# Lower tiles of a graph kernel's matrix by crossbar transpose in place of TensorE

## The chip, the cores and the metric

The kernel runs on one core of a Trainium2 chip. The metric is the device time of one execution in microseconds; lower is better. Engines are named as in the profile: PE is TensorE, DVE VectorE, ACT ScalarE, POOL GpSimd, SP the engine that issues the DMAs.

## The reference

```python
h = relu(layernorm(x))                     # x: (8, 1024, 512) float32
z_l, z_g, v = h @ W_lang.T, h @ W_grav.T, h @ W_V.T
zn  = z_l / max(norm(z_l), 1e-8)
A_l = max(zn @ zn.T, 0) * not_eye          # symmetric, 1024 x 1024
A_g = exp(-d2 / (2 sigma^2)) * not_eye     # d2 = |z_g[n] - z_g[m]|^2
K_l, K_g = [A * adj / max(rowsum(A * adj), 1e-8) for A in (A_l, A_g)]
K   = sigmoid(gate) * K_l + (1 - sigmoid(gate)) * K_g
out = x + (K @ v) @ W_O.T
```

Each of the 8 batch items does this by itself. A_l and A_g are symmetric; the adjacency is not.

## The kernel before, in words

**Tiles.** A batch has T = 8 row tiles of 128. L and G (0 and 1) name the two halves, A_l and A_g. Every product runs on float16 pairs, a high and a low part, in three passes. `W_V` and `W_O` are multiplied once at the start, so that one aggregation a row gives the output.

**A's halves.** Since A is symmetric, PE computes only the tiles on and above the diagonal, in row order ("diag" and 20 "off" pieces of up to 4 tiles), into the ring of four PSUM banks. DVE's `finish` writes them as float32 into `tri`, and ACT's `exp_row(i)` takes G's row i through the exponential. The tiles below the diagonal of row i are the transposes of tiles (j, i), j < i. Before, `raws(m, i)` has PE transpose them from `tri` into the banks of `raw_bank`, and `mask` reads them there.

**A row of K.** On DVE, `mask(b, i, m, last)` multiplies a row of A with the adjacency row, the lower part from `raw_bank` and the rest from `tri`, and adds up the row sums; after G, five short operations end with `wr`, the two factors of the row (called wr(i) below). ACT's `scale_language(i)` scales the L row, DVE's `combine(i)` adds the G row, ACT's `high_row(i)` and DVE's `low_row(i)` split K into the two float16 parts in `kn_of[i % 2]`. SP's `transposes(i)` sends them through the DMA crossbar into `KT_of[i % 3]`, and PE's `aggregate(i)` (24 matmuls) multiplies with v. DVE adds x in `xr` and SP stores it.

**Stages and orders.** The order of each engine is written out by hand, and each executes its own list in order; semaphores do the rest. A batch goes through diag, v (with the next batch's layer norm and split of h on the other engines), the off pieces, and then the z stage: steps s = 0 to 8, in each of which PE computes two z products of the *next* batch and the aggregation of row s - 1, while DVE masks row s + 2. The last batch (`last`) has no next one and has an order of its own, with a lead of 3 rows. In the off stage, tables (`MASK_AT`, `SCALE_AT`, `COMBINE_AT`, `SPLIT0_AT`) say behind which off piece a step of rows 0 and 1 comes.

**Adjacency.** Two buffers in `adjm`. `load_adj(i)` on SP waits for wr(i - 2); POOL's `clear_diagonal(i)` zeroes the diagonal and releases `mask(i, L)`.

```python
for s in range(T + 1):                       # PE, z stage
    if s < T:
        z_next(2 * s)
        if s + ahead < T: raws(L, s + ahead)
    for k in z_behind(s): z_next(k)
    if s + ahead < T: raws(G, s + ahead)
    if s > 0: aggregate(s - 1)
```

Of the kernel before, what the change touches and what calls it, by code (L numbers as in the profile page):

```python
# [30 lines left out]
I32 = mybir.dt.int32  # L31
ALU = mybir.AluOpType
# [3 lines left out]
P = 128  # L36
# [12 lines left out]
def gnn_kernel(nc, x, adj, w_lang, w_grav, w_v, w_o, gate_logit, log_sigma, out):  # L49
# [6 lines left out]
    ROW_AT = [sum(T - r for r in range(i)) for i in range(T + 1)]  # L56
# [71 lines left out]
    MASK_AT = {5: (0, L), 7: (0, G), 9: (1, L), 11: (1, G)}  # L128
    SCALE_AT = {8: 0, 12: 1}
# [5 lines left out]
    KT_DMA = 2 * 16  # L135
# [4 lines left out]
    with ExitStack() as ctx:  # L140
# [9 lines left out]
        colT_bank = kv_bank  # L150

# [9 lines left out]
        tri = sb("tri", [P, 2, ROW_AT[T] * P])  # L161
# [77 lines left out]
        corner_done, exp_ready = sem("corner_done"), sem("exp_ready")  # L239
        raw_full, raw_masked = sem("raw_full"), sem("raw_masked")  # L240
# [15 lines left out]
        def kt_landed(b, i):  # L256

            return KT_DMA * nth(len(range(i % KN, T, KN)), b, i // KN)

        def adj_turn(b, i):  # L260

            return (b * T + i) % AB, (b * T + i) // AB + 1

# [49 lines left out]
        def product_bank(i, last):  # L313

            return raw_bank[2] if last and i % 2 == 1 else kv_bank

        def tri_at(m, i, j, n):

            at = (ROW_AT[i] + j - i) * P
            return tri[:, m, at:at + n * P]  # L320
# [29 lines left out]
        def _(sp):  # L350
# [47 lines left out]
            def batch(b, last):  # L398
# [9 lines left out]
                def transposes(i):  # L408

                    for part, split in ((HI, k_hi), (LO, k_split)):  # L410
# [12 lines left out]

                for i in range(AB, 2 * AB):
                    load_adj(b, i)
                lag = KN if last else 2
                for s in range(T + lag):

                    if s >= lag:
# [4 lines left out]
                    if s < T:  # L434
                        transposes(s)
                    if s >= lag:
# [12 lines left out]
        def _(pool):  # L449
# [55 lines left out]

            def batch(b, last):
                pool.wait_ge(sq_ready, nth(1, b, 0))
                nc.gpsimd.tensor_tensor(nrm[:, :], sq[:, L, :], half_pos[:, :], ALU.pow).then_inc(nrm_ready, 1)
                if not last:
                    steps[0] = 0  # L510
                    for i in range(T):
                        layernorm(b + 1, i)
                for i in range(AB, T if last else T + AB):
                    clear_diagonal(b, i)
# [7 lines left out]
        def _(act):  # L522
# [55 lines left out]
            def batch(b, last):  # L578
# [10 lines left out]
                for kind, k in order(last)[DG:]:  # L589
# [19 lines left out]
                    if kind == "off" and ends_row(k):  # L609
                        exp_row(b, off_pieces[k][1])  # L610
                    if kind == "off" and k in SCALE_AT:
# [6 lines left out]
                for s in range(T + 1):  # L618

                    if s < T and not last:  # L620
                        if s > 0:
                            high_row(b, last, s)
# [3 lines left out]
                    for k in z_behind(s):  # L626
                        if not last:
                            high("z", b + 1, k, where["z", k][0])
                    if s + ahead < T:
                        scale_language(b, s + ahead)  # L630

            def high_row(b, last, i):
# [7 lines left out]
                nc.scalar.activation(kn_of[i % 2][:, HI, :], masked(L, i), ACT.Copy).then_inc(k_hi, 1)  # L640

# [20 lines left out]
        def _(dve):  # L662
# [100 lines left out]
            def mask(b, i, m, last):  # L763
# [8 lines left out]
                scalar, op = ((0.0, ALU.max), (1.0, ALU.min))[m]  # L772
# [351 lines left out]
```

## Time and profile before

| what | value |
|---|---|
| time, median of 3 runs | 1313.92 us (1311.89 to 1313.98) |
| time of the profiled execution | 1311.93 us |
| span of the profiled execution | 1310.2 us |
| TensorE clock granted | 1.00 throughout |
| busy share PE, DVE, ACT, POOL | 98%, 61%, 33%, 12% |
| DMA queue's share of 16 engines | 41.6% |

The span goes from the first to the last instruction of the profile. Busy shares are means over stages with different loads; what counts for a change is which engine others wait for in the stage where it is made. Of the 8 batches the rows below show mostly the third, from 393 to 552 us. The starts of matmuls are exact, their ends are modelled and run into the next start.

### The profile page before, as it was taken

What the parts mean: (1) busy time and instruction counts of PE and PEld (TensorE: products, weight loads), DVE (VectorE), ACT (ScalarE), POOL (GpSimd) and SP (SyncE); (2) the same over time, 40 slices, a digit from 0 to 9 for tenths busy, and PEclk for the clock granted to TensorE, in tenths of its full rate; (3) what the DMA queues carried; (4) which work ended last, traced back from release to release, by engine and by line L of the source; (5) the groups of instructions that cost most, each with busy time, mean ns of one, the idle gap of its engine ahead of it and who ended that gap; (6) DMA issues with size and microseconds to landing.
All of it is one profiled execution on the core that took longest, in us unless ns stands there. A gap on an engine that the chain in (4) does not pass through costs nothing.

```text
span 1310.2 us, 20390 instructions
## 1 busy us (share of the span) xinstructions
PE 1290.2 (98%) x7995; PEld 709.1 (54%) x7995; DVE 802.4 (61%) x2134; ACT 431.5 (33%) x703; POOL 160.6 (12%) x409
## 2 busy tenths in 40 slices
PE   7999999999999999999999999999999999999998
PEld 4465554655546555555556465564554655546554
DVE  5456774467735676366862677536775367743685
ACT  4334331343214332152331533215332253322231
POOL 4112010210002101030000300112010120100000
PEclk9999999999999999999999999999999999999999
DMA  6015265334644345442554415534264243651147
GB/s 241 1 34 110 67 155 127 90 81 94 154 106 114 65 109 133 113 113 49 136 136 115 97 49 135 139 97 97 57 158 124 82 99 79 145 129 33 49 105 185
DMA packets 233599, 137.65 MB, mean 105 GB/s; under 512 B 198688, under 2 KB 198688, under 8 KB 233504
## 3 DMA queue, kind: packets, MB, share of 16 engines
q1 hardware_dynamic: 233504, 136.36, 41.6%
q8 instruction: 63, 1.03, 0.3%
q14 instruction: 32, 0.26, 0.1%
HBM read 71.30 MB, written 16.78 MB: 67 GB/s over the span
## 4 chain that ended last, share of the span: by engine, by line
PE 85%; DVE 6%; ACT 3%; POOL 2%; issue 2%; DMA 1%; POOLq 0%; SPq 0%; DVEq 0%
PE bank L933 57%; PE bank L1077 23%; PE bank L920 4%; DVE v L676 1%; ACT KT L530 1%; DVE stats L690 1%; POOL ln L476 1%; PE bank L979 1%; DVE kn L682 1%; ACT v L525 1%; DVE mask_g L811 1%; POOL ln L479 0%; ACT tri L585 0%; DMA tri<-in_L_gnn_W_O_dram 0%; POOL ln L478 0%
## 5 line engine op out<-in xcount | busy, mean ns | idle before, releaser
L933 PE MATMUL bank<-zT 128*128 128x128 f16 (+3 forms) x3456 | 381.2, 272 | 0.0
L933 PE MATMUL bank<-hT,W 128*128 128x512 f16 x1536 | 349.1, 379 | 0.0
L933 PEld LDWEIGHTS bank<-zT 128*128 128x128 f16 x3456 | 258.5, 98 | 119.9
L1077 PE MATMUL bank<-v,KT 128*128 128x512 f16 x1152 | 256.1, 379 | 0.0
L933 PEld LDWEIGHTS bank<-hT,W 128*128 128x128 f16 x1536 | 150.0, 98 | 168.5 <-issue 0.6
L1077 PEld LDWEIGHTS bank<-v,KT 128*128 128x128 f16 x1152 | 112.7, 98 | 128.9 <-issue 0.2
L933 PE MATMUL bank<-W,hT 128*128 128x512 f16 x768 | 170.4, 379 | 3.8 <-ACT rows L604 3.8
L525 ACT ACTIVATE zT<-bank 128x512 f16<-128x512 f32 x128 | 75.2, 593 | 293.3 <-PE bank L933 293.3
L676 DVE TENSOR_TENSOR zT<-bank,zT 128x512 f16<-128x512 f32 x128 | 88.2, 689 | 123.3 <-ACT zT L525 123.2
L839 DVE SCALAR_TENSOR_TENSOR tri<-bank,col,rows 128x512 f32<-128x512 f32 (+3 forms) x160 | 93.6, 589 | 78.2 <-PE bank L933 77.0
L500 POOL TENSOR_SCALAR_AFFINE_SELECT adjm<-adjm 128x128 f32<-128x128 f32 x64 | 49.8, 779 | 721.7 <-DMA adjm<-in_adj_dram 721.7
L644 ACT ACTIVATE mask_l<-mask_l,wr 128x1024 f32<-128x1024 f32 x64 | 73.5, 1148 | 169.3 <-DVE wr L791 169.3
L933 PEld LDWEIGHTS bank<-W,hT 128*128 128x128 f16 x768 | 73.5, 98 | 88.7 <-ACT rows L604 5.0
L796 DVE SCALAR_TENSOR_TENSOR mask_l<-mask_g,wr,mask_l 128x1024 f32<-128x1024 f32 x64 | 82.2, 1284 | 52.1 <-ACT mask_l L644 51.4
L653 ACT ACTIVATE tri<-tri,beta 128x1024 f32<-128x1024 f32 (+3 forms) x64 | 49.6, 775 | 189.3 <-DVE tri L839 189.2
L906 DVE SCALAR_TENSOR_TENSOR xr<-bank,vun,xr 128x512 f32<-128x512 f32 x64 | 47.9, 748 | 92.9 <-PE bank L1077 85.2
L1077 PE MATMUL bank<-v,rows 128*128 128x512 f16 x384 | 85.5, 379 | 1.1 <-DVE xr L906 1.1
L920 PE MATMUL bank<-ident,tri 128*128 128x128 f32 x496 | 72.9, 277 | 8.5 <-DMA tri<-in_L_gnn_W_O_dram 6.4
L920 PEld LDWEIGHTS bank<-ident,tri 128*128 128x128 f32 x496 | 61.8, 143 | 28.4 <-issue 6.7
L676 DVE TENSOR_TENSOR v<-bank,v 128x512 f16<-128x512 f32 x64 | 44.1, 690 | 49.0 <-ACT v L525 48.8
L530 ACT ACTIVATE KT<-KT,ln 128x512 f32<-128x512 f32 x56 | 45.5, 812 | 52.1 <-POOL ln L481 51.5
L1077 PEld LDWEIGHTS bank<-v,rows 128*128 128x128 f16 x384 | 37.5, 98 | 44.9 <-DVE xr L906 1.6
(102 smaller groups left out, 916.2 us busy)
## 6 DMA issues: line engine op xcount, KB each, us to landing
adjm<-in_adj_dram SPq DMA_DIRECT2D x64, 512.0 KB, 3.2
xr<-in_x_dram SPq DMA_DIRECT2D x64, 256.0 KB, 2.9
out_dram<-xr SPq DMA_DIRECT2D x64, 256.0 KB, 2.3
KT<-in_x_dram SPq DMA_DIRECT2D x56, 256.0 KB, 3.2
v<-in_x_dram SPq DMA_DIRECT2D x4, 512.0 KB, 12.0
tri<-in_L_gnn_W_O_dram SPq DMA_DIRECT2D x1, 1024.0 KB, 5.5
tri<-in_L_gnn_W_V_dram SPq DMA_DIRECT2D x1, 1024.0 KB, 8.2
tri<-in_L_gnn_W_lang_dram SPq DMA_DIRECT2D x1, 1024.0 KB, 11.2
```

The costliest lines, as they stand in the source:

```text
L500: nc.gpsimd.affine_select(out=d, in_=d, compare_op=ALU.not_equal, fill=0.0, base=0, pattern=[[-1, P]], channel_multiplier=1).then_inc(adj_ ...
L525: nc.scalar.activation(split_target(kind, k, HI), split_source(kind, where), ACT.Copy).then_inc(hi_ready[kind], 1)
L530: nc.scalar.activation(t, t, ACT.Relu, bias=ln[:, i, 3:4], scale=ln[:, i, 1:2]).then_inc(h_ready, 1)
L644: nc.scalar.activation(masked(L, i), masked(L, i), ACT.Copy, scale=wr[:, i % 2, L:L + 1]).then_inc(lscaled, 1)
L653: nc.scalar.activation(t, t, ACT.Exp, scale=beta[:, 0:1]).then_inc(exp_ready, 1)
L676: nc.vector.tensor_tensor(split_target(kind, k, LO), split_source(kind, where), split_target(kind, k, HI), ALU.subtract).then_inc(lo_ready ...
L796: nc.vector.scalar_tensor_tensor(masked(L, i), masked(G, i), wr[:, i % 2, G:G + 1], masked(L, i), ALU.mult, ALU.add).then_inc(k_ready, 1)
L839: return nc.vector.scalar_tensor_tensor(tri_at(m, i, j, n), src, col[:, m, i:i + 1], rows[:, m, j * P:(j + n) * P], op, op)
L906: nc.vector.scalar_tensor_tensor(xr[:, i % 2, :], product_bank(i, last)[:, :], vun[:, 0:1], xr[:, i % 2, :], ALU.mult, ALU.add).then_inc(o ...
L920: return nc.tensor.transpose(dst, src, ident[:, :])
L933: last = nc.tensor.matmul(dst, lhs(pl), rhs(pr), start=at == 0, stop=at == n - 1)
L1077: last = nc.tensor.matmul(product_bank(i, last_batch)[:, :], KT_of[i % KN][:, pl, j, :], v[:, pr, j, :], start=at == 0, stop=at == T * len ...
```

## The change

For all batches but the last, the lower tiles no longer come from PE.

- POOL's `split_planes(b, m, i)` copies tiles (0..i-1, i) of `tri` into `plane`, as two planes of 16-bit words (all low halfwords of the float32 values, then all high ones). The first four tiles go in one instruction, thanks to a new layout of `tri` (`tile_at`), the others in one each. It waits until the previous row's planes have been transposed, for off pieces (L) or the exponential (G). It stands ahead of `clear_diagonal(i)`.
- SP's `transpose_planes(m, i)` sends 2 i blocks of 128 x 128 through the crossbar into `planeT`. It stands in step s = i - 3 behind the K row's transpose and the store.
- ACT's `merge_planes(b, m, i)` interleaves the two planes again into the lower part of the row's mask buffer: 256 i elements of 2 bytes.
- `mask` then multiplies in place, in one instruction for the lower part.
- One crossbar transpose of 16 blocks per K row replaces two of 8; it waits for the low half. In SP's order it now stands ahead of the store.
- `high_row` and `low_row` of row s + 1 move to the end of step s, ahead of ACT's scaling and DVE's G mask of row s + 2.
- The banks of `raw_bank` serve as further banks for the aggregation: four in turn instead of one.

```diff
+            return T * i + j if i < T // 2 else T * T - (T + 1) * i + j
+    MERGE_AT = {6: (L, 1), 8: (G, 1), 14: (L, 2), 16: (G, 2)}
+        product_banks = {False: [kv_bank] + raw_bank[::-1], True: [kv_bank, raw_bank[2]]}
+        plane = sb("plane", [P, 2, 2 * (T - 1) * P], U16)
+        planeT = sb("planeT", [P, 2, 2 * (T - 1) * P], U16)
...
                 def transposes(i):
 
+                    if not last:
+                        sp.wait_ge(k_split, nth(T, b, i))
+                        sp.sem_inc(kt_begun, 1)
+                        sp.dma_start_transpose(KT_of[i % KN].rearrange("p a j n -> p (a j) n"),
+                                               kn_of[i % 2].rearrange("p a n -> p (a n)")).then_inc(kt_ready[i % KN], 16)
+                        return
...
+                def transpose_planes(m, i):
+
+                    if i > 1:
+                        sp.wait_ge(merged[m], nth(T - 1, b, i - 2))
+                    sp.wait_ge(planes_ready[m], nth(T - 1, b, i - 1))
+                    sp.sem_inc(plane_begun, 1)
+                    sp.dma_start_transpose(planeT[:, m, 0:2 * i * P].rearrange("p (c n) -> p c n", n=P),
+                                           plane[:, m, 0:2 * i * P]).then_inc(plane_landed[m], 16)
...
+            def split_planes(b, m, i):
+
+                if i > 1:
+                    pool.wait_ge(plane_landed[m], 16 * nth(T - 1, b, i - 2))
+                if m == L:
+                    pool.wait_ge(off_done, nth(OFF, b, off_piece(L, i - 1, i)))
+                else:
+                    pool.wait_ge(exp_ready, nth(T, b, i - 1))
+                for j, n, words in column(m, i):
+                    ins = nc.gpsimd.tensor_copy(planes_of(plane, m, i)[:, :, j:j + n, :], words)
+                ins.then_inc(planes_ready[m], 1)
...
+                if not last:
+                    for m in (L, G):
+                        split_planes(b, m, 1)
                 for i in range(AB, T if last else T + AB):
+                    if not last and i < T:
+                        for m in (L, G):
+                            split_planes(b, m, i)
                     clear_diagonal(b, i)
...
+            def merge_planes(b, m, i):
+
+                act.wait_ge(plane_landed[m], 16 * nth(T - 1, b, i - 1))
+                if m == L and i > 2:
+                    act.wait_ge(k_split, nth(T, b, i - 3))
+                if m == G and i > 1:
+                    act.wait_ge(k_ready, nth(T, b, i - 2))
+                nc.scalar.activation(halves(masked(m, i)[:, 0:i * P].bitcast(U16).rearrange("p (j f) -> p j f", j=i)),
+                                     planes_of(planeT, m, i), ACT.Copy).then_inc(merged[m], 1)
...
+                if i > 0 and not last:
+                    dve.wait_ge(merged[m], nth(T - 1, b, i - 1))
+                    nc.vector.scalar_tensor_tensor(masked(m, i)[:, 0:i * P], masked(m, i)[:, 0:i * P], scalar,
+                                                   row[:, 0:i * P], op, ALU.mult, accum_out=part[:, i, m, 0:1])
...
-                        if s + ahead < T:
+                        if s + ahead < T and last_batch:
                             raws(L, s + ahead)
```

PE in the z stage of a batch that is not the last, steps 3 and 4 (L920 and L1008 are the transposes, L933 and L1021 a z product of 12 matmuls or two, L1077 and L1165 an aggregation). Before:

```order
L933 MATMUL bank<-hT,W 128x512 x12
L920 MATMUL bank<-ident,tri 128x128 x5
L933 MATMUL bank<-hT,W 128x512 x12
L920 MATMUL bank<-ident,tri 128x128 x5
L1077 MATMUL bank<-v,rows 128x512 x24
L933 MATMUL bank<-hT,W 128x512 x12
L920 MATMUL bank<-ident,tri 128x128 x6
L933 MATMUL bank<-hT,W 128x512 x12
L920 MATMUL bank<-ident,tri 128x128 x6
L1077 MATMUL bank<-v,KT 128x512 x24
```

After:

```order
L1021 MATMUL bank<-hT,W 128x512 x24
L1165 MATMUL bank<-v,rows 128x512 x24
L1021 MATMUL bank<-hT,W 128x512 x24
L1165 MATMUL bank<-v,KT 128x512 x24
```

The transposes are gone, and nothing has come in their place.

ACT in the same stage. L644 and L728 are the scaling, L640 and L714 the high half of K, L525 and L594 the high half of a z product, L723 the merges. Before:

```order
L525 ACTIVATE zT<-bank 128x512 x2
L644 ACTIVATE mask_l<-mask_l,wr 128x1024
L640 ACTIVATE kn<-mask_l 128x1024
L525 ACTIVATE zT<-bank 128x512 x2
```

After:

```order
L594 ACTIVATE zT<-bank 128x512 x2
L714 ACTIVATE kn<-mask_l 128x1024
L728 ACTIVATE mask_l<-mask_l,wr 128x1024
L723 ACTIVATE mask_l<-planeT 128x2x896
L723 ACTIVATE mask_g<-planeT 128x2x896
L594 ACTIVATE zT<-bank 128x512 x2
```

The two merges of row 7 stand between the scaling of row 6 and the z product that DVE's next step begins with.

SP and POOL in step 4, after the change. SP:

```order
L441 DMA_TRANSPOSE KT<-kn 128x16x128
L395 DMA out_dram<-xr 128x512
L464 DMA_TRANSPOSE planeT<-plane 128x14x128 x2
L384 DMA xr<-in_x_dram 128x512
L419 DMA adjm<-in_adj_dram 128x1024
```

POOL, for row 7:

```order
L566 COPY plane<-tri 128x2x512
L566 COPY plane<-tri 128x2x128 x3
L566 COPY plane<-tri 128x2x512
L566 COPY plane<-tri 128x2x128 x3
L551 AFFINE_SELECT adjm<-adjm 128x128 x3
```

SP's plane transposes of row 7 are queued behind the K transpose of row 4 and the store of row 2, and POOL's eight copies stand ahead of the clearing of row 7.

## Rows read from the trace of the kernel before

**Rows 1.** Page, head and part 1: span, busy time and share of each engine.
```profile
span 1310.2 us, 20390 instructions
...
PE 1290.2 (98%) x7995; PEld 709.1 (54%) x7995; DVE 802.4 (61%) x2134; ACT 431.5 (33%) x703; POOL 160.6 (12%) x409
```

**Rows 2.** Timeline of PE, third batch: start, length, engine, line, output<-input, count.
```profile
393.06 10.88 PE L933 MATMUL bank<-zT 128*128 128x128 f16 x192
...
445.63 0.38 PE L920 MATMUL bank<-ident,tri 128*128 128x128 f32 x2
445.85 17.13 PE L933 MATMUL bank<-zT 128*128 128x128 f16 x132
462.82 2.75 PE L933 MATMUL bank<-hT,W 128*128 128x512 f16 x12
...
516.39 0.93 PE L920 MATMUL bank<-ident,tri 128*128 128x128 f32 x7
517.16 2.75 PE L933 MATMUL bank<-hT,W 128*128 128x512 f16 x12
...
538.64 5.34 PE L1077 MATMUL bank<-v,KT 128*128 128x512 f16 x24
543.82 2.75 PE L933 MATMUL bank<-hT,W 128*128 128x512 f16 x12
546.41 5.34 PE L1077 MATMUL bank<-v,KT 128*128 128x512 f16 x24
551.59 10.88 PE L933 MATMUL bank<-zT 128*128 128x128 f16 x192
```

**Rows 3.** Timeline of DVE, z stage: wr, combine, output and low half.
```profile
472.17 0.16 DVE L791 TENSOR_TENSOR wr<-deg,wk 128x2 f32<-128x2 f32 x1
473.55 1.28 DVE L796 SCALAR_TENSOR_TENSOR mask_l<-mask_g,wr,mask_l 128x1024 f32<-128x1024 f32 x1 [1.22 <-ACT mask_l L644]
...
480.24 0.16 DVE L791 TENSOR_TENSOR wr<-deg,wk 128x2 f32<-128x2 f32 x1
...
491.54 0.75 DVE L906 SCALAR_TENSOR_TENSOR xr<-bank,vun,xr 128x512 f32<-128x512 f32 x1
492.20 1.22 DVE L801 TENSOR_TENSOR rows<-mask_l,rows 128x1024 f16<-128x1024 f32 x1
```

**Rows 4.** Timeline of ACT, third batch: two exponentials and a high half.
```profile
436.09 1.15 ACT L653 ACTIVATE tri<-tri,beta 128x1024 f32<-128x1024 f32 x1 [3.42 <-DVE tri L839]
...
459.71 0.72 ACT L653 ACTIVATE tri<-tri,beta 128x512 f32<-128x512 f32 x1 [2.94 <-DVE tri L839]
...
482.43 0.57 ACT L525 ACTIVATE zT<-bank 128x512 f16<-128x512 f32 x1
```

**Rows 5.** Timeline of SP, z stage: time in which it issues DMAs.
```profile
463.87 2.61 SPq L413 DMA_TRANSPOSE KT<-kn  x2
...
483.59 0.34 SPq L367 DMA_DIRECT2D out_dram<-xr  x1
```

**Rows 6.** Windows: length, busy of PE, PEld, DVE, ACT, POOL, clock, DMA share, GB/s.
```profile
464.90:468.10 3.20, 3.20 (x18) 1.62 (x16) 3.17 (x9) 1.39 (x3) 0.00 (x0) 1.00 0.85 164
445.60:449.60 4.00, 4.00 (x36) 2.55 (x35) 3.11 (x10) 1.15 (x1) 0.29 (x1) 1.00 0.40 131
502.50:514.50 12.00, 12.00 (x64) 6.22 (x62) 8.15 (x23) 3.29 (x4) 1.12 (x1) 1.00 0.53 135
```

**Rows 7.** Timeline of POOL: memset and select at the start, selects of the adjacency.
```profile
29.93 1.80 POOL L489 MEMSET spread<- 128x2048 bf16 x1
...
36.54 2.00 POOL L492 TENSOR_SCALAR_AFFINE_SELECT spread<-spread 128x2048 bf16<-128x2048 bf16 x1 [0.50 <-POOL spread L492]
...
448.99 0.29 POOL L500 TENSOR_SCALAR_AFFINE_SELECT adjm<-adjm 128x128 f32<-128x128 f32 x1 [18.45 <-DMA adjm<-in_adj_dram]
...
492.35 1.22 POOL L500 TENSOR_SCALAR_AFFINE_SELECT adjm<-adjm 128x128 f32<-128x128 f32 x1 [7.50 <-DMA adjm<-in_adj_dram]
```

**Rows 8.** Timeline of DVE, start of the program.
```profile
30.63 1.18 DVE L715 COPY wide<-wmax 128x128 f32<-128x128 f32 x1
```

More of the change, by code:

```diff
@@ L31 @@
 I32 = mybir.dt.int32
+U16 = mybir.dt.uint16
 ALU = mybir.AluOpType
@@ L55, in gnn_kernel, with tile_at @@
     ZT = 2 * KC * HALF
-    ROW_AT = [sum(T - r for r in range(i)) for i in range(T + 1)]
+    TILES = T * (T + 1) // 2
+    def tile_at(i, j):
+        return T * i + j if i < T // 2 else T * T - (T + 1) * i + j
     off_pieces = []
@@ L313, in product_bank @@
         def product_bank(i, last):
-            return raw_bank[2] if last and i % 2 == 1 else kv_bank
+            return product_banks[last][i % len(product_banks[last])]
         def tri_at(m, i, j, n):
-            at = (ROW_AT[i] + j - i) * P
+            at = tile_at(i, j) * P
             return tri[:, m, at:at + n * P]
@@ L427, in batch @@
                 for s in range(T + lag):
-                    if s >= lag:
+                    if s >= lag and last:
                         store(b, s - lag)
@@ L435, in batch @@
                         transposes(s)
+                    if s >= lag and not last:
+                        store(b, s - lag)
+                    if not last and s + 3 < T:
+                        for m in (L, G):
+                            transpose_planes(m, s + 3)
                     if s >= lag:
@@ L512, in batch @@
                         layernorm(b + 1, i)
+                if not last:
+                    for m in (L, G):
+                        split_planes(b, m, 1)
                 for i in range(AB, T if last else T + AB):
+                    if not last and i < T:
+                        for m in (L, G):
+                            split_planes(b, m, i)
                     clear_diagonal(b, i)
@@ L610, in batch @@
                         exp_row(b, off_pieces[k][1])
+                    if kind == "off" and k in MERGE_AT and not last:
+                        merge_planes(b, *MERGE_AT[k])
                     if kind == "off" and k in SCALE_AT:
@@ L628, in batch @@
                             high("z", b + 1, k, where["z", k][0])
+                    if s + 1 < T and not last:
+                        high_row(b, last, s + 1)
                     if s + ahead < T:
                         scale_language(b, s + ahead)
+                    if s + 3 < T and not last:
+                        for m in (L, G):
+                            merge_planes(b, m, s + 3)
             def high_row(b, last, i):
@@ L897, in batch @@
                             low("z", b + 1, k, where["z", k][0])
+                    if s + 1 < T and not last:
+                        low_row(b, s + 1)
                     if s + ahead < T and not last:
@@ L1014, in raws @@
                             if before is not None:
-                                pe.wait_ge(raw_masked, nth(RAW, b, before))
+                                pe.wait_ge(raw_masked, before + 1)
                             if m == L:
@@ L1053, in batch @@
                         gram(m, i, j, n, bank_[:, 0:n * P]).then_inc(full["off"], 1)
-                        if k == RAW1_AT:
+                        if k == RAW1_AT and last_batch:
                             raws(L, 1)
@@ L1092, in batch @@
                         z_next(k)
-                    if s + ahead < T:
+                    if s + ahead < T and last_batch:
                         raws(G, s + ahead)
```

30 lines of the change are left out of this document (20 added, 10 removed).

## The prediction

> **What bounds the kernel now.** I read the page first. PE is busy for 1290.2 of 1310.2 us [rows 1], so time is gained only by taking work from PE, and lost only where the new path makes PE wait. The PE timeline of the third batch [rows 2] shows this stretch without a gap: a product of 12 matmuls every 2.59 us (543.82 to 546.41) and an aggregation of 24 every 5.18 us (538.64 to 543.82). The starts of the rows are to be read, since the length printed for a row overlaps the next. The transposes of the lower tiles stand between them: 7 tiles from 516.39 to 517.16, 2 tiles from 445.63 to 445.85, which is 0.11 us a tile either way. The other timelines tell how much room the followers have: DVE's chain for one row of K, from one wr to the next, takes 8.07 us (472.17 to 480.24) where it doesn't wait for PE [rows 3], and PE needs 2 x 2.59 + 5.18 = 10.36 us for the same step without transposes.
>
> **What leaves PE.** 56 tiles in each of the 7 batches that are not the last (28 for each half of A): 56 x 0.11 = 6.16 us a batch, 43.1 us in all. The last batch keeps its transposes. If nothing new makes PE wait, the profiled execution goes from 1311.93 to 1268.8 us. The median of before stands 1.99 us above that execution, so the sum against the median is 1313.92 - 43.1 = 1270.8, about 1271 us.
>
> **What has to stay hidden.** On PE the third batch would begin its z stage at 462.82 - 0.22 = 462.6. Aggregation i then starts at 473.0 + 10.36 i up to i = 5 (524.8), aggregation 6 at 532.6, the last at 540.3. Each needs its K row's crossbar transpose landed. That row goes through the following new costs, for row i.
>
> *ScalarE's merges.* Each writes 256 i elements. ScalarE's rows give 1.15 us at 1024 and 0.72 at 512 elements [rows 4], that is 0.84 ns an element and 0.29 fixed. One merge of row 3 is 0.94 us, of row 4 1.15, 5 1.37, 6 1.58, 7 1.80; all 14 of a batch are 16.1 us, on an engine that is busy for a third of the span. Below this I see no reason; above, a 2-byte element written every 4 bytes might cost twice the slope, which adds 0.64 to 1.5 us to one merge. I take the plain slope, since the rows at 1024 and 512 fit a line whatever the type.
>
> The merges stand in the chain. ScalarE runs them after the scaling of the previous row and ahead of the next z product's high half (0.57 us [rows 4]), which DVE needs before its mask. DVE's combine (1.20 us to the next start, [rows 3]) falls under the merges. So the chain from wr to wr is 8.07 - 1.20 + 0.57 + two merges = 7.44 + two merges: 9.3, 9.7, 10.2, 10.6 and 11.0 us for rows 3 to 7, 50.9 together. The split of row 1 now comes ahead of wr(2), so wr(2) is at 472.3 + 1.2 = 473.5, and wr(7) at 524.4. Against PE's 10.36 the chain loses little: it starts with a lead.
>
> *SP and the crossbar.* Two transposes of 8 blocks occupied SP for 2.61 us from 463.87 [rows 5] and had landed at 468.1, when the DMA share falls [rows 6]: 0.163 us of SP and 3.20 x 0.85 / 16 = 0.17 us of the 16 DMA engines a block. One transpose of 16 blocks should cost the same as two of 8; it begins 1.1 us later (it waits for the low half), and 3 us are free there. The planes add 112 blocks a batch: 18.3 us on SP, 19 on the DMA engines. For row 7 these are 28 blocks, 4.6 us of SP and 4.8 of DMA. DMA now carries 0.53 x 12.00 = 6.4 us in a row's time [rows 6]; with row 7's planes 11.2 in a period of 11.0, with row 6's 10.5 in 10.6. The queue is full for two rows, and no more. In SP's order a row's K transpose stands behind the adjacency load that waits for the next wr (a plain DMA such as the store takes 0.34 us of SP, [rows 5]). Transpose 6 is therefore issued at 524.7, lands 4.2 us later at 528.9, and PE wants it at 532.6: **3.7 us of slack**, the smallest I find behind the whole chain. Rows 2 to 5 have 4.7 to 5 by the same count and carry less accumulated lateness; row 7 has 6.
>
> *POOL's copies.* No row shows a copy on POOL. The nearest are the affine selects: 0.29 us at 128 elements, 2.00 at 2048 [rows 7], 0.89 ns an element with 0.18 fixed; the memset of 2048 elements (1.80) bounds it below. Row 7 has 3584 elements in 8 instructions: 3.2 + 1.4 = 4.6 us, row 6 3.8, row 5 3.0. From above, an affine select of 128 elements took 1.22 us at 492.35, while DVE's split ran from 492.20 to 493.42 [rows 3, 7]: 0.9 us more for each instruction at worst, and row 7 would be 12 us. POOL has the time from the landing of row 6's L planes to the issue of row 7's G planes. The first is at wr(4) + 9.3: SP comes to those planes at + 3.6, after DVE's combine and output (0.75 us, [rows 3]) have released the store ahead of them, and the DMA engines have an adjacency load (4.00 x 0.40 = 1.6 us, [rows 6]), a K row (2.7), a store (1.0, half of what is left of the 6.4) and 12 blocks (2.0) to move from + 1.9 on. The second is at wr(5) + 3.6 + 2.3, a period of 10.2 later, so + 16.1. That leaves 6.8 us. I take 4.6 and a sixth of the waits, about 6: it just fits. The clearing of the adjacency stands behind a copy and needs its row 13 us later, which is enough.
>
> *DVE against POOL.* That select ended with DVE's low_row, which reads two SBUF inputs. The reverse is seen once, in another form: DVE's copy of 128 x 128 elements at 30.63 took 1.18 us while POOL's memset ran from 29.93 to 31.73 [rows 7, 8]. By the Trainium skill, SBUF — State Buffer, "SBUF: two separate sides", whichever of a two-input DVE operation and a GpSimd instruction that reads SBUF starts first holds the shared ports for its whole length; the two rows agree, and the rule would have POOL's copies lengthen DVE's chain as well. DVE's four such operations of a row (two masks, the combine, the split) could each wait for one copy of 1024 elements (1.09 us): nothing to 4.4 us a row. The copies start when planes land, and much of them falls into ScalarE's merges, when DVE stands idle anyway. I take 0.5 us a row, 2.5 us over five rows, below the slack of 3.7. So no new wait of PE, and DVE gains nothing worth a number (its masks read the lower part in one piece instead of one or two).
>
> **The forecast** is therefore the whole 43.1 us, **1271 us**, chance 0.50, with its own range 1267 to 1277 (an execution's spread, and a stall of up to 0.8 us a batch).
>
> **Rival 1: the chain is late by more than the slack.** If DVE waits for one long copy in each of five rows, lateness is 5.5 us, PE stalls 5.5 - 3.7 = 1.8 us a batch: 12.6 us, 1284. If six of POOL's eight copies of row 7 also wait for DVE, they take 10.0 us, 3.2 more than is free, of which the margin at the merge (row 7's G planes land 1.4 us before ScalarE comes to them) takes 1.4: PE then stalls 3.6 us a batch, 25 us, 1296. For it speaks how little each margin is; against it that DVE idles under the merges. Chance 0.35, nearly all below 1302.
>
> **Rival 2, slower: POOL's copy costs twice the select.** At 1.8 ns an element row 7 takes 7.9 us, with half of the waits 11.6, row 6 9.3, row 5 7.2, against 6.8 free and the margin of 1.4. That is 3.4 + 1.1 = 4.5 us late; DVE, waiting for one copy of twice the length in rows 5 to 7 (2.0 us each), adds 6 to 7. Less the slack this is 7.1 us a batch, more than the 6.16 removed: 1271 + 7 x 7.1 = 1321. It decides once the lateness passes 3.7 + 6.16 = 9.9 us a batch, at about 1.7 ns an element. The rows speak for 0.89. Chance 0.09. The Trainium skill bears on it: GPSIMD Engine Reference, under the per-element model, gives about 1.8 cycles an element at 1.2 GHz as the best of an unrolled loop, but 1.03 where the port binds. The select's slope agrees with the second figure and not with the first.
>
> **Rival 3: planes cross slower than K rows.** At twice the 0.17 us a block, rows 5, 6 and 7 would need 13.2, 14.6 and 15.9 us of the DMA engines, 3.0, 4.0 and 4.9 more than their periods; less the slack PE would stall 8.2 us a batch: 1271 + 57 = 1328. That the K rows are blocks of the same kind on the same queue speaks against it. Chance 0.04. That the change doesn't do what it says I can set aside: PE's own order has no transpose left in the z stages of the seven batches, and these ran without a gap around them.
>
> **The numbers.** The cases: 1271 (0.50), 1277 to 1302 (0.35), slower (0.12, of Rivals 2 and 3 the part past their points), between (0.03). The range takes in the first and nearly all of the second: 1267 to 1302. A difference of 0.2% (2.6 us) is about what a measurement of this kernel can tell. Faster 0.86, same 0.02, slower 0.12.
>
> **What the profile after would show.** Right: PE busy near 1247 us; two diagonal blocks 152.4 us apart instead of 158.5; no gap ahead of aggregations 5 to 7; the merges on the line 0.29 + 0.84 ns an element; copies of 1024 elements near 1.1 us when alone; wr(7) some 51 to 53 us behind wr(2). Rival 1: PE waits for the crossbar ahead of aggregation 6 or 7, and two-input operations of DVE longer than before. Rival 2: copies of 1024 elements near 2 us, and ScalarE waiting for planes ahead of its last merges. Rival 3: long landings of the plane transposes with the DMA share at 1. The forecast fails if PE shows more than 1 us of waiting in each z stage.

## The result, and the profile after

The changed kernel takes 1298.51 us (median of 4 runs, 1296.08 to 1300.17), the kernel before beside it 1313.95 us (4 runs, 1311.89 to 1314.22): a ratio of 0.9884, with a 95% interval of 0.9866 to 0.9903. That is 15.4 us gained, of the 43 in the forecast. The profiled execution took 1298.19 us.

The head of its page, busy time, the chain's shares and the DMA queue, against [rows 1]:

```profile
span 1296.4 us, 19907 instructions
...
PE 1256.1 (97%) x7603; PEld 664.8 (51%) x7603; DVE 837.6 (65%) x2050; ACT 544.0 (42%) x801; POOL 281.3 (22%) x591
...
q1 hardware_dynamic: 335200, 162.05, 54.5%
...
PE 47%; DVE 26%; ACT 13%; issue 8%; DMA 4%; POOL 2%; SPq 0%; ACTq 0%; POOLq 0%; DVEq 0%
```

PE lost 392 matmuls and 34.1 us of work, but the span fell by 13.8 only: PE is busy for 1256.1 of 1296.4 us, where before it was for all but 20.0. DVE has 84 instructions fewer and 35 us more of busy time, twice the 17.5 us (2.5 us a batch) that the forecast gave to its waits.

PE's timeline of the third batch, against [rows 2]:

```profile
392.60 10.88 PE L1021 MATMUL bank<-zT 128*128 128x128 f16 x192
...
525.13 5.34 PE L1165 MATMUL bank<-v,rows 128*128 128x512 f16 x24
530.31 2.75 PE L1021 MATMUL bank<-hT,W 128*128 128x512 f16 x12
536.24 5.34 PE L1165 MATMUL bank<-v,KT 128*128 128x512 f16 x24 [3.18 <-DMA KT<-kn]
...
549.19 10.88 PE L1021 MATMUL bank<-zT 128*128 128x128 f16 x192
```

The batch takes 549.19 - 392.60 = 156.6 us. The first diagonal blocks of all eight batches start at 78.61, 235.50, 392.60, 549.19, 705.50, 860.22, 1016.80 and 1171.94: **156.19 us in the mean**, where it was 158.53 before and 152.4 in the forecast. Seven times the 2.34 us is 16.4 us gained. (The first batch starts 2.6 us later than in the profile of before. It doesn't follow the edits: of the kernels below some start it at 75.9 to 76.1 and some at 77.9 to 78.6. Why isn't shown.) The product ahead of aggregation 6 ends at about 532.9, and PE then waits for the transpose of K row 6. PE's waits for K transposes that the profile names KT<-kn (total, count, longest):

```profile
PE bank L1165 <- DMA KT<-kn: 19.4, 9, 3.2
```

Nine waits, 19.4 us, of which 0.4 is in the last batch. With 1.5 us in two waits for other rows' transposes the timeline has 20.5 us in the seven batches, 2.93 us a batch; 18.3 of it, 2.62 a batch, is ahead of aggregation 6. SP's timeline around it:

```profile
529.92 0.33 SPq L419 DMA_DIRECT2D adjm<-in_adj_dram  x1
530.37 3.55 SPq L441 DMA_TRANSPOSE KT<-kn  x1
...
537.17 2.77 SPq L441 DMA_TRANSPOSE KT<-rows  x1
```

The transpose is issued at 530.4, where the prediction had 524.7. It stands behind the adjacency load, which waits for wr(7), as predicted; wr(7) came at 529.74, which is 5.8 us later than forecast if both are counted from the start of the batch. So what was late is the chain, and PE waits for its last link.

Who made the chain late can be read on three engines. DVE, between mask and wr:

```profile
481.72 1.65 DVE L870 SCALAR_TENSOR_TENSOR mask_g<-tri,adjm 128x640 f32<-128x640 f32 x1
...
483.61 1.03 DVE L877 TENSOR_SCALAR deg<-deg 128x2 f32<-128x2 f32 x1
...
506.58 0.93 DVE L879 TENSOR_TENSOR wr<-deg,wk 128x2 f32<-128x2 f32 x1
...
529.33 0.17 DVE L877 TENSOR_SCALAR deg<-deg 128x2 f32<-128x2 f32 x1
```

POOL in the same stretch:

```profile
436.85 0.40 POOL L566 COPY plane<-tri 128x256 uint16<-128x256 uint16 x1 [5.55 <-ACT tri L737]
438.46 0.62 POOL L566 COPY plane<-tri 128x512 uint16<-128x512 uint16 x1 [1.21 <-DVE tri L927]
...
481.47 3.48 POOL L566 COPY plane<-tri 128x1024 uint16<-128x1024 uint16 x4 [3.21 <-DMA planeT<-plane]
...
506.46 5.08 POOL L566 COPY plane<-tri 128x1024 uint16<-128x1024 uint16 x8 [5.02 <-DMA planeT<-plane]
```

An operation of two elements takes 0.17 us alone (at 529.33, POOL idle) and 1.03 us at 483.61, where POOL's four copies run from 481.47 to 484.95. The RECIPROCAL and the TENSOR_REDUCE of two elements that stand beside it are not lengthened: 166 and 159 ns in the mean of the program, as in experiment 3 without the copies. The mask of 640 elements was issued at 481.72, while the first of them ran, and took 1.65 us. The copies themselves cost what was forecast: 0.40 us at 256 and 0.62 at 512 elements, 0.86 ns an element (0.89 taken), row 7's eight in 5.08 us here and up to 5.8 in other batches ("4.6 and a sixth of the waits", about 6). ACT, at the last merges:

```profile
518.46 1.15 ACT L728 ACTIVATE mask_l<-mask_l,wr 128x1024 f32<-128x1024 f32 x1 [4.30 <-DVE wr L879]
519.51 2.21 ACT L723 ACTIVATE mask_l<-planeT 128x1792 uint16<-128x1792 uint16 x1
521.60 2.18 ACT L723 ACTIVATE mask_g<-planeT 128x1792 uint16<-128x1792 uint16 x1
523.64 1.04 ACT L594 ACTIVATE zT<-bank 128x512 f16<-128x512 f32 x2
```

The merges are dearer than the 1.80 us of the forecast, and both stand between the scaling and the z product's high half that DVE needs next. In the z stages ACT never waits for planes (1.0 us in the whole program, all of it for row 1).

Windows of two stretches behind a wait of PE and of one in which row 7's planes cross (columns as in [rows 6]):

```profile
221.00:225.00 4.00, 3.82 (x12) 1.52 (x13) 0.61 (x2) 0.00 (x0) 0.00 (x0) 0.63 0.67 157
378.40:381.00 2.60, 2.60 (x7) 0.94 (x8) 0.30 (x1) 0.00 (x0) 0.00 (x0) 0.50 0.38 85
514.80:525.00 10.20, 10.20 (x48) 4.66 (x49) 6.20 (x14) 6.54 (x6) 0.29 (x1) 1.00 1.05 242
```

Row 7's planes fill the queue as forecast (share 1.05, 242 GB/s). After three waits (of 2.93, 3.23 and 2.04 us) PE went on at a granted clock of 0.50 (1.2 of 2.4 GHz) for 2 to 3 us. The aggregations behind them took 6.54, 6.46 and 6.86 us instead of 5.18, 4.3 us in all. **The shortfall is then accounted for but for 1.5 us**: it is 3.76 us a batch against the 152.43 of experiment 4, 26.3 in seven, of which 20.5 are waits and 4.3 the slower clock.

### The profile page after: what moved, and what is told of

Read it like the earlier page. It is cut to its first block, busy times and chain, and to the rows that moved or that the text cites. A ratio compares the mean times of both kernels' runs of the same rounds, so it can differ in the third digit from the quotient of the medians.

```text
span 1296.4 us, 19907 instructions
## 1 busy us (share of the span) xinstructions
PE 1256.1 (97%) x7603; PEld 664.8 (51%) x7603; DVE 837.6 (65%) x2050; ACT 544.0 (42%) x801; POOL 281.3 (22%) x591
## 3 DMA queue, kind: packets, MB, share of 16 engines
q1 hardware_dynamic: 335200, 162.05, 54.5%
## 4 chain that ended last, share of the span: by engine, by line
PE 47%; DVE 26%; ACT 13%; issue 8%; DMA 4%; POOL 2%; SPq 0%; ACTq 0%; POOLq 0%; DVEq 0%
PE bank L1021 37%; PE bank L1165 8%; ACT mask_g L723 4%; ACT mask_l L723 4%; DMA KT<-kn 3%; DVE mask_g L870 3%; DVE mask_g L859 3%; DVE zT L760 2%; DVE mask_l L859 2%; DVE kn L889 2%; DVE rows L889 2%; DVE mask_l L870 2%; DVE v L760 1%; DVE deg L877 1%; ACT zT L594 1%
## 5 line engine op out<-in xcount | busy, mean ns | idle before, releaser
L1021 PE MATMUL bank<-zT 128*128 128x128 f16 (+3 forms) x3456 | 380.1, 272 | 0.0
L1021 PE MATMUL bank<-hT,W 128*128 128x512 f16 x1536 | 341.1, 379 | 0.0
L1021 PEld LDWEIGHTS bank<-zT 128*128 128x128 f16 x3456 | 258.5, 98 | 121.4
L1165 PE MATMUL bank<-v,KT 128*128 128x512 f16 x1152 | 260.6, 384 | 20.1 <-DMA KT<-kn 19.4
L1021 PEld LDWEIGHTS bank<-hT,W 128*128 128x128 f16 x1536 | 150.0, 98 | 179.6 <-issue 0.6
L566 POOL COPY plane<-tri 128x256 uint16<-128x256 uint16 (+3 forms) x182 | 144.6, 829 | 270.3 <-DMA planeT<-plane 182.8
L1165 PEld LDWEIGHTS bank<-v,KT 128*128 128x128 f16 x1152 | 113.2, 99 | 160.9 <-issue 18.0
L728 ACT ACTIVATE mask_l<-mask_l,wr 128x1024 f32<-128x1024 f32 x64 | 73.5, 1149 | 239.5 <-DVE wr L879 239.5
L1021 PE MATMUL bank<-W,hT 128*128 128x512 f16 x768 | 170.4, 379 | 3.7 <-ACT rows L673 3.7
L1021 PEld LDWEIGHTS bank<-W,hT 128*128 128x128 f16 x768 | 73.7, 98 | 88.5 <-ACT rows L673 4.9
L884 DVE SCALAR_TENSOR_TENSOR mask_l<-mask_g,wr,mask_l 128x1024 f32<-128x1024 f32 x64 | 85.3, 1332 | 52.2 <-ACT mask_l L728 51.5
L594 ACT ACTIVATE zT<-bank 128x512 f16<-128x512 f32 x128 | 70.2, 582 | 110.5 <-PE bank L1021 110.4
L551 POOL TENSOR_SCALAR_AFFINE_SELECT adjm<-adjm 128x128 f32<-128x128 f32 x64 | 25.8, 404 | 375.6 <-DMA adjm<-in_adj_dram 358.4
L1165 PE MATMUL bank<-v,rows 128*128 128x512 f16 x384 | 85.5, 379 | 1.3 <-DMA rows<-rows 0.8
L723 ACT ACTIVATE mask_l<-planeT 128x256 uint16<-128x256 uint16 (+6 forms) x49 | 65.8, 1343 | 1.0 <-DMA planeT<-plane 1.0
L654 ACT ACTIVATE tri<-bank 128x128 f32<-128x128 f32 x128 | 25.1, 282 | 96.1 <-PE bank L1021 96.1
```

The costliest lines, as they stand in the source:

```text
L566: ins = nc.gpsimd.tensor_copy(planes_of(plane, m, i)[:, :, j:j + n, :], words)
L594: nc.scalar.activation(split_target(kind, k, HI), split_source(kind, where), ACT.Copy).then_inc(hi_ready[kind], 1)
L723: nc.scalar.activation(halves(masked(m, i)[:, 0:i * P].bitcast(U16).rearrange("p (j f) -> p j f", j=i)), planes_of(planeT, m, i), ACT.Copy ...
L728: nc.scalar.activation(masked(L, i), masked(L, i), ACT.Copy, scale=wr[:, i % 2, L:L + 1]).then_inc(lscaled, 1)
L884: nc.vector.scalar_tensor_tensor(masked(L, i), masked(G, i), wr[:, i % 2, G:G + 1], masked(L, i), ALU.mult, ALU.add).then_inc(k_ready, 1)
L1021: last = nc.tensor.matmul(dst, lhs(pl), rhs(pr), start=at == 0, stop=at == n - 1)
```

## The experiments

Two theories stood after the result. **A, the place in the queue**: what costs time is that K row 6's transpose is issued behind the adjacency load, and so behind wr(7). **B, the chain**: POOL's copies, which hold up DVE, and merges that cost more than forecast make the chain from wr to wr late, whatever stands in SP's queue. From experiment 2 on the expectations split B: there B is the merges, and **C** is POOL's copies against DVE.

### 1. The K transpose ahead of the adjacency load

```diff
-                    if s < T:
+                    if s < T and (last or s == 0):
                         transposes(s)
...
+                    if s + 1 < T and not last:
+                        transposes(s + 1)
                     if not last and s + 2 * AB < T + AB:
                         load_adj(...)
```

> SP issues the K transpose of row s + 1 ahead of the adjacency load that waits for wr(s + 2), nothing else changed. Theory A (place in the queue: PE waits because transpose 6 is released by wr(7) and then stands behind a 512 KB load): transpose 6 is issued when the split of row 6 is done (527.9 us in the third batch instead of 530.4), lands about 4.3 us later, before PE wants it at 533.1; the wait of 3.2 us and the slow clock behind it go; batches come every 152.5 to 153.5 us, time 1271 to 1277. Theory B (the whole chain of ScalarE, DVE and POOL is too slow for PE, whatever the queue does): PE's waits move to aggregation 7 and stay near 3 us a batch, time 1294 to 1300.

It took 1283.20 us (1282.28 to 1284.17), ratio 0.9772 [0.9758, 0.9787]: between A's figures and B's, so neither holds alone. PE's timeline and SP's in its second batch:

```profile
370.80 5.34 PE L1167 MATMUL bank<-v,KT 128*128 128x512 f16 x24 [1.06 <-DMA KT<-kn]
...
380.20 5.34 PE L1167 MATMUL bank<-v,KT 128*128 128x512 f16 x24 [1.47 <-DMA KT<-rows]
```

```profile
366.21 1.98 SPq L441 DMA_TRANSPOSE KT<-kn  x1
368.23 0.92 SPq L419 DMA_DIRECT2D adjm<-in_adj_dram  x1
```

The transpose now goes out ahead of the load, and PE still waits, 9.7 us over the batches where it was 20.5, now ahead of both of the last aggregations. With no load directly ahead, transpose 6 takes 4.4 to 4.6 us from issue to aggregation. The place in the queue is worth 15 us; the chain is late without it: 56.2 us from wr(2) to wr(7), 1.5 longer than in the change (means of the second to the seventh batch, here and below). The 1.5 us are waits of DVE again: the lower G masks took 49.8 us over the program where they took 39.4, as POOL's copies now come at another time.

### 2. The G merge behind the high half

ACT merges G's planes of the next row only behind the z product's high half, so that DVE gets it one merge (up to 2.2 us) sooner. Nothing is left out.

```diff
+                    if 0 < s and s + 2 < T and not last:
+                        merge_planes(b, G, s + 2)
                     if s + ahead < T:
                         scale_language(b, s + ahead)
                     if s + 3 < T and not last:
-                        for m in (L, G):
-                            merge_planes(b, m, s + 3)
+                        merge_planes(b, L, s + 3)
```

> ScalarE merges G's planes of a row one step later, behind the z product's and K's high halves, so that only the L merge stands between one wr and DVE's next mask. Theory B (the merges lengthen the chain: 1.12 ns an element where 0.84 was taken, two in a row): each wr period loses 0.9 to 2.2 us, wr(7) comes 5 to 7 us earlier, transpose 6 lands before PE wants it, 1271 to 1278. Theory C (POOL's copies against DVE through the shared ports are what makes the chain late): periods shrink by less than 0.5 us each, since the copies then meet DVE when it is busy, and the time stays at 1290 to 1299.

**1271.98 us** (1270.8 to 1272.12), ratio 0.9684 [0.9668, 0.9700]. ACT's timeline at the last merges, and PE's at the end of the same batch:

```profile
502.24 1.15 ACT L729 ACTIVATE mask_l<-mask_l,wr 128x1024 f32<-128x1024 f32 x1 [3.15 <-DVE wr L880]
503.30 2.20 ACT L724 ACTIVATE mask_l<-planeT 128x1792 uint16<-128x1792 uint16 x1
505.37 1.05 ACT L594 ACTIVATE zT<-bank 128x512 f16<-128x512 f32 x2
506.31 1.05 ACT L715 ACTIVATE kn<-mask_l 128x1024 f16<-128x1024 f32 x1
507.26 2.22 ACT L724 ACTIVATE mask_g<-planeT 128x1792 uint16<-128x1792 uint16 x1
```

```profile
520.35 2.75 PE L1022 MATMUL bank<-hT,W 128*128 128x512 f16 x12
522.94 5.34 PE L1166 MATMUL bank<-v,KT 128*128 128x512 f16 x24
...
530.71 5.34 PE L1166 MATMUL bank<-v,KT 128*128 128x512 f16 x24
```

Scaling to high half is 505.37 - 502.24 = 3.1 us, against 523.64 - 518.46 = 5.2 above. The chain from wr(2) to wr(7) takes 46.9 us instead of 54.7, a batch 152.43, and PE waits nowhere in the z stages, though the transpose still stands behind the load. So with the chain on time, the place in the queue costs nothing. But C's figure of 1290 to 1299 is no proof against C: the copies still hold up DVE here (832.6 us busy), and the edit gives back more than the merges cost beyond their forecast, since it takes a whole merge out of each step. This version beats both kernels by more than their intervals.

### 3. Without POOL's copies

Each group of copies becomes one memset of two elements. This leaves out the splitting into planes; the planes' transposes and merges stay.

```diff
+            nc.gpsimd.memset(plane[:, :, :], 0)
...
-                for j, n, words in column(m, i):
-                    ins = nc.gpsimd.tensor_copy(planes_of(plane, m, i)[:, :, j:j + n, :], words)
+                ins = nc.gpsimd.memset(plane[:, m, 0:2], 0)
                 ins.then_inc(...)
```

> POOL's copies of the planes are left out (a memset of two elements stands for each row and half), so the lower part of A is wrong; transposes and merges are as in the change. Theory C: the chain loses what DVE waits for POOL, about 2.5 us over the five rows by the lengthened operations in the trace, and up to 4 if planes also come earlier; PE waits 0 to 1 us a batch and its clock stays up: 1271 to 1280. Theory B alone: 1292 to 1299.

1270.06 us (1269.58 to 1272.13), 0.9675 [0.9661, 0.9690], batches of 152.4 us: without the copies nearly the whole 43 us are there (42.1 against the kernel before beside it), dear merges and all. Groups of the trace by line, of the changed kernel:

```profile
L870 DVE SCALAR_TENSOR_TENSOR mask_g<-tri,adjm 128x1024 f32<-128x1024 f32 (+3 forms) x64 | 62.3, 973 | 0.0
L877 DVE TENSOR_SCALAR deg<-deg 128x2 f32<-128x2 f32 x64 | 24.8, 387 | 2.2
L879 DVE TENSOR_TENSOR wr<-deg,wk 128x2 f32<-128x2 f32 x64 | 15.5, 242 | 2.2
```

and of this one, where nothing on DVE was touched:

```profile
L870 DVE SCALAR_TENSOR_TENSOR mask_g<-tri,adjm 128x1024 f32<-128x1024 f32 (+3 forms) x64 | 48.2, 754 | 0.0
L877 DVE TENSOR_SCALAR deg<-deg 128x2 f32<-128x2 f32 x64 | 10.9, 170 | 2.2
L879 DVE TENSOR_TENSOR wr<-deg,wk 128x2 f32<-128x2 f32 x64 | 10.3, 161 | 2.2
```

Same instructions, 14.1, 13.9 and 5.2 us less; the lower mask (L859) 5.8 and the combine 2.8 less. The chain from wr(2) to wr(7) takes 51.65 us instead of 54.7, and wr(2) itself comes 1.6 us sooner after the diagonal block: 4.65 us a batch. As ACT doesn't wait for planes in the z stages with the copies either, these are DVE's waits for POOL.

No term is the cause by itself. PE waits nowhere in the z stages when the copies are gone and the merges stay dear (here), nor when one merge is out of the way and the copies stay (experiment 2).

### 4. Without any planes

No copies, plane transposes or merges; the mask takes its lower part, at the same size, from the first row of tri instead.

```diff
-                    dve.wait_ge(merged[m], ...)
-                    ... masked(m, i)[:, 0:i * P] ...
+                    ... tri_at(m, 0, 0, i) ...
-                        split_planes, transpose_planes, merge_planes
```

> No planes at all: no copies, no plane transposes, no merges; DVE's mask takes the lower part from the first row of A in tri instead, so that its work is as long as in the change. The lower part of A is wrong. If PE's transposes were worth the 6.16 us a batch that the rows gave, batches come every 152.4 us and the time is 1269 to 1273; if part of that time would have passed anyway, it stays above 1275.

1272.08 us (1270.03 to 1272.44), 0.9684 [0.967, 0.9699]; batches of 152.43 us (six of the seven): PE's own saving is 158.53 - 152.43 = 6.1 us a batch (6.16 forecast), and this is all there is to get. Experiment 2 gets it all.

### 5. Both edits of 1 and 2

> The G merge behind and the K transpose ahead of the adjacency load, together. With the G merge behind, PE already shows no wait in the z stages and batches come every 152.43 us, so if PE is all that bounds it, this is 1270 to 1273, the same as with the G merge alone. If the queue order were worth something by itself, it would be below 1269.

1271.99 us (1269.37 to 1272.03), 0.9687 [0.9672, 0.9701]. Nothing on top of experiment 2: the two repair the same wait.

### 6. A K row in two transposes again

```diff
-                    if not last:
-                        ...
-                        sp.dma_start_transpose(KT_of[i % KN]..., kn_of[i % 2]...)
-                        return
...
-    return 16 * (rows_per_batch * b + (i // KN + 1) * (2 if b == B - 1 else 1))
+    return 32 * (rows_per_batch * b + (i // KN + 1))
```

> The change with a K row again crossing in two transposes of 8 blocks, high part and low part each as soon as it is split, at the same place in SP's order. Theory A says that transpose 6 waits for wr(7) and the load behind it in either form: same time, 1295 to 1300. If the one transpose of 16 blocks itself is slower to issue or land (5.7 us measured, against 4.2 for two of 8 before), this lands 1 us or more earlier and gives back 1 us in each of 7 batches, with less of the slow clock: 1287 to 1292.

1296.18 us (1291.39 to 1298.03), 0.9869 [0.9844, 0.9894]. The wait ahead of aggregation 6 is 2.26 us in the mean instead of 2.62, but the 2.3 us between the medians lie within the intervals, and the kernel before was 1.7 us faster beside this one. Inconclusive: one transpose or two makes little difference here, and the runs don't tell of which sign.

### 7. The adjacency's clearing first

```diff
+                    clear_diagonal(b, i)
                     if not last and i < T:
                         for m in (L, G):
                             split_planes(b, m, i)
-                    clear_diagonal(b, i)
```

> The change with POOL's clearing of row i ahead of the copies of row i, instead of behind. Where the clearing comes first it waits for the adjacency load, which follows wr(i - 2), and the copies wait with it. In the trace the load of row i lands before the planes of row i - 1 for rows 4 to 7, so for these nothing changes; for row 3 the copies wait for the load behind wr(1) (455.8 us instead of 450.0 in the third batch), and its planes are not issued before 465.9. So I expect the same time within 2 us, 1295 to 1301. If the order mattered, the chain would start later and lose up to 3 us a batch: 1315 and more.

1316.20 us (1314.93 to 1319.95, 7 runs), 1.0028 [1.0016, 1.0040]: no gain is left, 17.7 us are lost against the change. The time that I expected was 1295 to 1301; it came out at the other that I had named, 1315 and more. I had taken the adjacency row to land ahead of the planes. POOL's timeline shows the opposite, and PE's what follows:

```profile
515.86 0.85 POOL L551 TENSOR_SCALAR_AFFINE_SELECT adjm<-adjm 128x128 f32<-128x128 f32 x1 [7.30 <-DMA adjm<-in_adj_dram]
516.67 6.17 POOL L566 COPY plane<-tri 128x1024 uint16<-128x1024 uint16 x8
```

```profile
532.21 7.03 PE L1165 MATMUL bank<-v,rows 128*128 128x512 f16 x24 [3.93 <-DMA rows<-rows]
```

The copies start 120.5 us after the batch's diagonal block instead of 113.9. ACT then waits 1.58 us for planes, the chain takes 59.0 us, and PE waits 3.6 to 4.6 us ahead of aggregation 5. The order that the change gives POOL carries more than the change's whole gain.

### 8. L's merge twice

The merge of L is done twice for rows 3 to 7; the second writes the same values.

```diff
+                if m == L and i > 2:
+                    merge().then_inc(again, 1)
+                    act.wait_ge(again, nth(T - 3, b, i - 3))
                 merge().then_inc(merged[m], 1)
```

> ScalarE does the L merge of rows 3 to 7 twice, one behind the other. It adds 1.0 + 1.3 + 1.6 + 1.9 + 2.1 = 7.9 us to the chain of a batch. Theory B (the slack is used up, and each further microsecond of the chain is one of PE's waiting): 7 to 8.5 us more a batch, 49 to 60 us in all, and a slower clock behind longer waits: 1347 to 1365, slower than the kernel before. If ScalarE's time were hidden, 1298 to 1305.

One run: 1378.75 us. 7.9 us of merges lengthen the chain by 9.8 (64.5 us), PE waits 10 to 14 us a batch, and its mean granted clock is 0.976. The 80 us are more than the 49 to 60 that I expected: once the slack is gone, a microsecond of the chain costs about 0.9 us of waiting in every batch, and a batch grew by 11.9 us, the rest of it with a slower clock.

### 9 and 10. The copies twice, alone and with the G merge behind

```diff
+                for turn in range(2):
+                    if turn:
+                        ins.then_inc(again, 1)
+                        pool.wait_ge(again, nth(2 * (T - 1), b, 2 * (i - 1) + m))
                     for j, n, words in column(m, i):
                         ins = nc.gpsimd.tensor_copy(...)
```

> POOL copies each row's planes twice, which is the price of 1.8 ns an element that the second rival of the prediction took. Row 7's copies take 9 to 10 us instead of 5.1. Theory C: planes of rows 6 and 7 land 2 to 5 us late, DVE waits for twice as many copies; the chain is 6 to 10 us longer, 1340 to 1370, slower than before. If POOL's price were hidden behind the wait for planes, below 1310.

One run: 1324.18 us beside one of 1314.28 for the kernel before; the chain takes 57.0 us. It is slower than before, as expected, but by 16 us less than the least that I expected. Rival 2 had 1321 for copies of twice the price, and the time is near that, but not by its mechanism. Row 7's copies take 10.6 us in the third batch, yet ScalarE waits for planes only once in the z stages, 0.4 us, where Rival 2 had 4.5 us a batch from that. What grew is DVE's busy time, 869.3 us against 837.6, and PE waits 3.7 to 6.1 us a batch.

> The doubled copies in the kernel with the G merge behind. That kernel's wr(7) comes about 8 us earlier than the change's, against a lateness of about 3.5 us that made PE wait, so it has 4 to 5 us to spare; doubled copies cost more than that: 1285 to 1320. If it stays at 1272, the G merge behind makes the kernel robust against POOL.

One run: 1286.89 us, PE waiting 1.0 to 2.4 us a batch. With the slack of experiment 2 the same load on POOL costs 15 us instead of 26, by single runs.

### 11. The merge writes densely

The merge writes the words one behind the other and reads the two planes in turn, where before it read one plane after the other and wrote every second 2-byte element.

```diff
-  ... activation(halves(masked(m, i)[:, 0:i * P]...rearrange("p (j f) -> p j f", j=i)),
-             planes_of(planeT, m, i), ...)
+  ... activation(masked(m, i)[:, 0:i * P]...rearrange("p (j n w) -> p j n w", j=i, w=2),
+             planes_of(planeT, m, i).rearrange("p w j n -> p j n w"), ...)
```

> The merges write the words one behind the other and read the two planes in turn, instead of reading dense and writing every second word; the result is the same. The merges of the change cost 1.12 ns an element, where ScalarE's float32 rows gave 0.84. If the write of 2 bytes in every 4 is the cause, the slope falls to 0.84, row 7's merge to 1.8 us, the chain by 2.4 us a batch, and the time to 1279 to 1286. If the 2-byte type or ScalarE's copy itself costs it, the slope and the time stay (1295 to 1300); if strided reading costs as much, also.

1275.01 us (1273.75 to 1278.81), 0.9704 [0.9688, 0.9720], 4 us below the range expected. Groups by form of the changed kernel, and then of this one (mean ns behind the busy time):

```profile
L723 ACT ACTIVATE mask_l<-planeT 128x1792 uint16<-128x1792 uint16 x7 | 15.4, 2204 | 0.0
L723 ACT ACTIVATE mask_l<-planeT 128x1024 uint16<-128x1024 uint16 x7 | 9.4, 1343 | 0.0
```

```profile
L723 ACT ACTIVATE mask_l<-planeT 128x1792 uint16<-128x1792 uint16 x7 | 13.3, 1895 | 0.7 <-DMA planeT<-plane 0.7
...
L723 ACT ACTIVATE mask_l<-planeT 128x1024 uint16<-128x1024 uint16 x7 | 8.1, 1159 | 0.0
```

1.12 ns an element became 0.95 (the forecast had 0.84). The stride of the write is part of the merge's price; what the rest is wasn't settled. The chain is 2.9 us shorter, at 51.8, and 4.6 us of PE's waits are left. It works like experiment 2, and does less: the chain comes sooner.

## Why the prediction fell short

The direction was right and the size of the gain wrong: 15.4 us of 43. The time lies inside the range only because the range took in Rival 1. By the prediction's own steps:

- **What leaves PE: right.** 6.1 us a batch by experiment 4, against 6.16.
- **SP and the crossbar: right in mechanism, one term left out.** The DMA engines are full for rows 6 and 7. But K transpose 6 was given 4.2 us from issue to aggregation and took 5.4 to 5.9 (5.65 in the mean). SP needs 3.4 to 3.7 us to issue its 16 blocks where 2.6 was taken, and the adjacency load of 512 KB goes out directly ahead. I had counted that load among the waits of the issue and not in the queue of the transfer. That is 1.4 us late; experiment 1, which takes the load from ahead of it, has 4.4 to 4.6 us.
- **ScalarE's merges: the term was mis-sized.** "I take the plain slope, since the rows at 1024 and 512 fit a line whatever the type": they are of one type, and the line was no evidence for another. 2.20 us at 1792 elements, not 1.80. The pairs of rows 3 to 7 cost 14.9 us from start to start, where 13.7 was taken, 1.2 more; the bound from above had it.
- **POOL's copies: right.** 0.86 ns an element, 5.1 to 5.8 us for row 7, and ScalarE doesn't wait for planes in the z stages.
- **DVE against POOL: this failed most.** "I take 0.5 us a row, 2.5 us over five rows": experiment 3 shows 4.65 us a batch, 1.6 of them before wr(2), where I counted nothing, and 3.1 after. I named four operations of a row that can wait, the masks, the combine and the split, and left the small ones out. The two-element operations that end in wr are all in the chain, and lost 19 us over the program. That "much of them falls into ScalarE's merges" held for the combine only (2.8 us over the program).

**The step that failed is the lateness: "2.5 us over five rows, below the slack of 3.7. So no new wait of PE".** In place of the 2.5 us stand 1.2 (merges) + 4.65 (DVE's waits), less about 0.8 that the chain's other links saved (by experiment 3, whose wr(7) comes 0.4 us later than the terms without any waits of DVE had it), and 1.4 in the transfer: 6.5 us. Less 3.7 this is 2.8, and PE's mean wait is 2.62 us a batch ahead of aggregation 6 and 2.93 in all. So this was Rival 1 in its place (the crossbar ahead of aggregation 6) and its sign (two-input operations longer). It had 0.35, the forecast 0.50. That its upper price (3.6 us a batch, 1296) comes so near is in part luck: half of that price was row 7's copies waiting for DVE, 10.0 us, and they took 5.1 to 5.8. The merges and the transfer, which Rival 1 didn't have, stand in its place. What spoke against it, "that DVE idles under the merges", was true of part of the chain, and the sum of terms each taken near its lower bound was compared with a slack smaller than the distance to their upper ones.

What no rival had is the clock: 4.3 us in three aggregations behind waits.

The Trainium skill, SBUF — State Buffer, "Who interferes with whom", has DVE operations with two SBUF inputs blocked by a GpSimd instruction that reads SBUF, and says that tensor_scalar can contend too, in a two-port mode. The trace agrees with the first: wr's two-element TENSOR_TENSOR took up to 0.93 us against 0.16 alone. deg's TENSOR_SCALAR took up to 1.03 us against 0.17; that fits the second, but the trace doesn't show in which mode it ran.

Of Rival 2, the price was refuted (0.86 ns an element). That copies at twice the price would make the change slower than before was borne out by the one run of experiment 9, not the path by which Rival 2 got there. Rival 3's doubled price isn't there: the queue's share rose from 41.6 to 54.5%, that is 23 us of the DMA engines a batch for the planes where 19 were taken, 0.21 us a block instead of 0.17.

## What to carry to other kernels

Where work leaves the bounding engine for a path of several others, add up the upper bounds of that path and compare them with its smallest slack, and look at once for an order that gives slack back: here the same work, with one merge moved behind the operation that the chain waits for, was worth another 26 us. Where another engine's instructions hold up a serial chain, small operations can pay as much as large ones (here up to 0.9 us for one of 0.17); count instructions there and not elements. And a duration is taken for an operation of the same type and stride, or from its upper bound.

## What the runs showed of the hardware that was not expected

- Two-element operations on DVE waited for a copy on POOL: TENSOR_SCALAR up to 1.03 us (387 ns in the mean against 170 without the copies), TENSOR_TENSOR up to 0.93 (242 against 161). DVE's busy time holds such waits: it rose by 35 us with 84 instructions fewer.
- ScalarE's copy of 16-bit elements with a write to every second one: 1.12 ns an element and 0.2 us; 0.95 with a dense write.
- PE's granted clock fell to 0.50 (1.2 GHz) after waits of 3.23 us (378.4 to 381.0), 2.93 (221.18 to 224, where the 4 us window shows 0.63) and 2.04 (692 to 694), but not after waits of 3.18 (536.24), 3.02 (1003.86) and 2.27 us (847.27): the length of the wait doesn't tell by itself.
- SP's time to issue a K row's transpose of 16 blocks grew from 1.3 us (DMA share 0.07, at 464.43) to between 3.2 and 5.2 us for rows 1 to 6 (share 0.89 at 474.63).
